# Both ends of the expert stage: an own sequence for the mixer's last steps, padding from two queues, and two sets of empty rows for spare blocks

### What does this kernel compute?

```python
# x: 16 batches x 512 tokens x 256 channels; modulation rows of the batch: mod = silu(c) @ wmod
h = layernorm(x) * (1 + ca) + sa
x = x + ga * hgrn(h)             # projections, causal conv of 4 taps, recurrence, RMS, output product
h = layernorm(x) * (1 + cb) + sb
rn = layernorm(h) * ln_gamma + ln_beta
probs = softmax(rn @ gate_w.T)   # 8 experts
rw, sel = top_k(probs, 2)
y[e] = gelu(h @ w1[e].T) @ w2[e].T        # 256 -> 512 -> 256, every expert
x = x + gb * sum(rw[k] * y[sel[k]])
```

### Which lines change?

- The last batch's `h2` rows have a buffer of their own (`h2_last`), in a part of the arena that the mixer no longer uses. Their normalisation moves from step 16 to the end of step 15 on ScalarE.
- Steps 15 to 17 have sequences of their own on VectorE and GpSimd. VectorE takes over from GpSimd the shift of `h2`, the residual sum and the low part of the last expert weights; the last rows are scaled and shifted in four pieces each. On GpSimd the deviations stand between other pieces of the scatters.
- `slots_b` has two buffers, in all steps.
- SyncE loads the last batch's gain rows in step 15, and the scale and shift rows behind them.
- Half of the 8 padding copies are issued by ScalarE, half by SyncE; the Gelu table is loaded before the barrier.
- There are two sets of empty rows in `sorted_x` and two sets of rows behind `out`; spare blocks take them in turn, and `until` counts filled blocks only.

```diff
-        slots_b = place(at, [2 * J], I32)
+        slots_b = [place(at, [2 * J], I32) for _ in range(2)]
+        other_tag = place(at, [SUB, 2])
+        h2_last = place(at, [J, ROW])
...
+        def final(n):
+            return isinstance(n, int) and n == B - 1
+        def rows_of(n, parity):
+            return h2_last if final(n) else h2[parity]
...
             @block.sync (step)
+                    if has(b) and not final(b):
+                        scale_rows()
                     if has(c):
                         x1_ok.wait(sp, c)
                         sp.dma_start(out[...], X[...]).then_inc(stored, 16)
+                        if not final(c):
+                            scattered.wait(sp, c - 2)
+                            gain_rows(h2[1 - s], c)
+                    if final(b):
+                        u_lo.wait(sp, b)
+                        ssq_ok.wait(sp, b)
+                        gain_rows(h2_last, b)
+                        scale_rows()
...
                 sp.dma_start(sorted_x[E * REGION:E * REGION + BLK, :].rearrange("(s p) c -> p s c", p=P),
                              padding).then_inc(padded, 16)
+                spare = sorted_x[E * REGION + BLK:E * REGION + 2 * BLK, :].rearrange("(s p) c -> p s c", p=P)
+                sp.dma_start(spare[:, :, 0:TOKEN], padding[:, :, 0:TOKEN]).then_inc(padded, 16)
+                sp.dma_start(spare[:, :, TOKEN:PICK + 1], other_tag).then_inc(padded, 16)
+                sp.dma_start(spare[:, :, P1:ROW], padding[:, :, P1:ROW]).then_inc(padded, 16)
...
-                for e in range(E):
+                for e in range(0, E, 2):
                     first = sp.value_load(free_i[0:1, e:e + 1], min_val=0, max_val=E * REGION - BLK)
                     sp.dma_start(sorted_x[bass.ds(first, BLK), :].rearrange("(s p) c -> p s c", p=P),
                                  padding).then_inc(padded, 16)
...
             @block.gpsimd (step)
+                    if final(b):
+                        rms_in.wait(pool, b)
+                        nc.gpsimd.tensor_tensor(rms, v4, minus_half[:], ALU.pow).then_inc(rms_ok.sem, 1)
+                        scatter_begin(h2[s], range(0, 2))
+                        rstd(c, moments3, mv3, v3, var3, r3, rstd3)
+                        scatter(h2[s], range(2, 4))
+                        rstd(b, moments2, mv2, v2, var2, r2, rstd2)
+                        scatter(h2[s], range(4, 2 * J))
+                        return
+                    if final(c):
+                        scatter_begin(h2[s], range(0, 3))
+                        rstd(c, moments3, mv3, v3, var3, r3, rstd3)
+                        scatter(h2[s], range(3, 2 * J))
+                        return
+                    if final(d):
+                        scatter_begin(h2_last, range(2 * J))
+                        return
...
             @block.scalar (step, then its end)
+                    if final(b):
+                        off2_ok.wait(act, b)
+                        rstd2.wait(act, b)
+                        for j in range(J):
+                            normalise(j, b, h2_last)
...
+                nc.scalar.preload_act_table(ACT.Gelu)
+                act.wait_ge(padding_ok, 2 + 2 * SUB)
+                act.wait_ge(free_ok, 1)
+                for e in range(1, E, 2):
+                    first = act.value_load(free_i[0:1, e:e + 1], min_val=0, max_val=E * REGION - BLK)
+                    act.dma_start(sorted_x[bass.ds(first, BLK), :].rearrange("(s p) c -> p s c", p=P),
+                                  padding).then_inc(padded, 16)
...
             @block.vector (step)
-                        scattered.wait(dve, d - 1)
-                        nc.vector.tensor_copy(slots_b, slots_f).then_inc(slot_ok.sem, 1)
+                        scattered.wait(dve, d - 2)
+                        nc.vector.tensor_copy(slots_b[s], slots_f).then_inc(slot_ok.sem, 1)
...
+                    def last_h2():
+                        cs_in.wait(dve, c)
+                        for j in range(J):
+                            normed2.wait(dve, c, j + 1)
+                            nc.vector.tensor_tensor(h2_last[:, j, 0:C], h2_last[:, j, 0:C], mod_cs[:, 1],
+                                                    ALU.mult).then_inc(last_scaled, 1)
+                        for j in range(J):
+                            dve.wait_ge(last_scaled, j + 1)
+                            nc.vector.tensor_tensor(h2_last[:, j, 0:C], h2_last[:, j, 0:C], mod_cs[:, 0],
+                                                    ALU.add).then_inc(h2_ok.sem if j == J - 1 else last_shifted, 1)
...
+                    if final(b):
+                        product_u()
+                        softmax()
+                        route()
+                        variance()
+                        scale_h2()
+                        shift_h2()
+                        statistics3()
+                        attend()
+                        residual()
+                        statistics2()
+                        nc.vector.memset(padding, 0.0).then_inc(zeroed, 1)
+                        offset2()
+                        pick()
+                        fill_padding()
+                        return
+                    if final(c):
+                        softmax()
+                        route()
+                        last_h2()
+                        statistics3()
+                        last_low_weights()
+                        pick()
+                        return
+                    if final(d):
+                        softmax()
+                        route()
+                        return
...
+                table_link(nc.vector.tensor_scalar(spare_i, spare_i, 1, None, ALU.bitwise_and))
+                table_link(nc.vector.tensor_copy(spare_f, spare_i))
...
-                nc.vector.tensor_scalar(from_row, row[0:1], float(E * REGION), None, ALU.min).then_inc(table_ok, 1)
+                table_link(nc.vector.tensor_scalar(row, row, float(E * REGION), None, ALU.min))
+                nc.vector.scalar_tensor_tensor(from_row, spare_f[0:1], float(BLK), row[0:1], ALU.mult,
+                                               ALU.add).then_inc(table_ok, 1)
...
-                until_link(nc.vector.tensor_tensor(done_f, done_f, spare_f, ALU.add))
```

More of the change, by code:

```diff
@@ L80, in build @@
         mod_rows = nc.dram_tensor("mod_rows", [B, 4 * C], F32, kind="Internal").ap()
-        sorted_x = nc.dram_tensor("sorted_x", [E * REGION + BLK, ROW], F32, kind="Internal").ap()
+        sorted_x = nc.dram_tensor("sorted_x", [E * REGION + 2 * BLK, ROW], F32, kind="Internal").ap()
         X = sb("X", [P, TILES, C])
@@ L429, in build @@
         free_i = place(at, [E], I32)[0:1]
+        assert at[0] >= 2 * 2 * M * HW // 2
+        h2_last = place(at, [J, ROW])
+        assert at[0] <= mixer_end - J * C - M * T
         assert at[0] <= EXPERT_WORDS
@@ L433, in build @@
         done_f, spare_f = place(at, [BLOCKS]), place(at, [BLOCKS])
+        spare_i = place(at, [BLOCKS], I32)
         done_i = place(at, [2, BLOCKS], I32)[0:1]
@@ L439, in build @@
         zeroed, free_ok = sem("zeroed"), sem("free_ok")
+        last_scaled, last_shifted = sem("last_scaled"), sem("last_shifted")
         dve_settled, pool_settled = sem("dve_settled"), sem("pool_settled")
@@ L511, in step, with scale_rows @@
                                      ).then_inc(ga_in.sem, 16)
-                    if has(b):
+                    def scale_rows():
                         h2_ok.wait(sp, b - 1)
@@ L518, in step, with gain_rows @@
                                      ).then_inc(cs_in.sem, 16)
+                    def gain_rows(rows, k):
+                        gain_in.wait(sp, k - 1)
+                        sp.dma_start(rows[:, :, GAIN:ROW],
+                                     mod_rows[bass.ds(k, 1), 3 * C:4 * C].unsqueeze(1).to_broadcast([P, J, C])
+                                     ).then_inc(gain_in.sem, 16)
+                    if has(b) and not final(b):
+                        scale_rows()
                     if has(c):
@@ L532, in _ @@
                 steps(sp, step, ahead=4, behind=2)
-                sp.wait_ge(padding_ok, 3)
+                sp.wait_ge(padding_ok, 2 + 2 * SUB)
                 sp.dma_start(sorted_x[E * REGION:E * REGION + BLK, :].rearrange("(s p) c -> p s c", p=P),
                              padding).then_inc(padded, 16)
-                sp.dma_start(out[N:N + BLK, :].rearrange("(s p) c -> p s c", p=P), padding[:, :, 0:C]
-                             ).then_inc(stored, 16)
+                spare = sorted_x[E * REGION + BLK:E * REGION + 2 * BLK, :].rearrange("(s p) c -> p s c", p=P)
+                sp.dma_start(spare[:, :, 0:TOKEN], padding[:, :, 0:TOKEN]).then_inc(padded, 16)
+                sp.dma_start(spare[:, :, TOKEN:PICK + 1], other_tag).then_inc(padded, 16)
+                sp.dma_start(spare[:, :, P1:ROW], padding[:, :, P1:ROW]).then_inc(padded, 16)
+                for n in range(2):
```

(146 more changed lines are left out.)

5 lines of the change are left out of this document (removed).

### What does the profiler show before the change?

One profiled execution on the slowest core, in us unless ns is written; L12 is line 12 of the kernel. 1 busy time (PEld: TensorE's weight loads), 2 busy tenths in 40 slices (PEclk: granted clock), 3 DMA queues, 4 the chain that ended last, 5 costly groups with the idle time before them and its releaser, 6 DMA issues. The chain is left out here.

```text
span 1034.0 us, 24327 instructions
## 1 busy us (share of the span) xinstructions
PE 855.4 (83%) x6272; PEld 632.4 (61%) x6273; DVE 723.5 (70%) x2256; ACT 400.5 (39%) x705; POOL 559.6 (54%) x445
## 2 busy tenths in 40 slices
PE   5798977968888788878871149999999999999993
PEld 3355544545454444545451139888899999999892
DVE  4568887867777878787874426776776777777672
ACT  3365546535563545545541022323233333333230
POOL 1034565675558655685566605555655555555563
PEclk9799998998888989899985569999999999999997
DMA  4201445334543455435455656777777777767673
GB/s 143 90 26 48 132 148 158 131 121 147 148 142 117 138 147 158 147 113 127 128 161 162 229 192 124 143 129 146 132 147 140 140 143 135 145 131 147 129 126 46
DMA packets 107374, 138.43 MB, mean 134 GB/s; under 512 B 9920, under 2 KB 92352, under 8 KB 107344
## 3 DMA queue, kind: packets, MB, share of 16 engines
q0 software_dynamic: 30688, 52.45, 23.9%
q1 hardware_dynamic: 57344, 66.74, 23.9%
q10 hardware_dynamic: 19312, 18.91, 6.3%
HBM read 72.15 MB, written 65.90 MB: 134 GB/s over the span
## 5 line engine op out<-in xcount | busy, mean ns | idle before, releaser
L1106 POOL DMA_INDIRECT out_x<-arena x142 | 229.1, 1614 | 205.5 <-DMA out_x<-arena 85.5
L1250 PE MATMUL bank<-WEH,arena 128*128 x568 | 154.9, 273 | 1.0 <-DVE arena L1192 1.0
L1234 PE MATMUL bank<-arena,WEH 128*128 128x256 f16 x568 | 155.5, 274 | 0.0
L1235 PE MATMUL bank<-arena,WEH 128*128 128x256 f16 x568 | 155.5, 274 | 0.0
L1236 PE MATMUL bank<-arena,WEL 128*128 128x256 f16 x568 | 155.4, 274 | 0.0
L567 POOL DMA_INDIRECT sorted_x<-arena x128 | 128.1, 1001 | 49.8 <-issue 35.2
L1252 PE MATMUL bank<-WEH,arena 128*128 x568 | 154.8, 273 | 0.0
L1251 PE MATMUL bank<-WEL,arena 128*128 x568 | 154.8, 273 | 0.0
L939 PE MATMUL bank<-arena,WFH 128*128 128x512 f16 x256 | 102.7, 401 | 36.9 <-DVE arena L818 36.9
L1147 ACT ACTIVATE arena<-bank 128x512 f32<-128x512 f32 x142 | 82.6, 596 | 120.4 <-PE bank L1236 94.8
L572 POOL TENSOR_TENSOR arena<-arena,minus_half 128x4 f32<-128x4 f32 x16 | 30.9, 1928 | 159.6 <-DVE arena L804 159.6
(11 more groups left out here) (186 smaller groups left out, 1937.7 us busy)
## 6 DMA issues: line engine op xcount, KB each, us to landing
arena<-sorted_x ACTq DMA_DIRECT2D x71, 260.0 KB
arena<-sorted_x SPq DMA_DIRECT2D x71, 256.0 KB
X<-in_x SPq DMA_DIRECT2D x16, 512.0 KB, 10.5
arena<-in_w SPq DMA_DIRECT2D x16, 512.0 KB, 3.4
out_x<-X SPq DMA_DIRECT2D x16, 512.0 KB, 5.3
arena<-mod_rows SPq DMA_DIRECT2D x16, 512.0 KB, 10.2
sorted_x<-arena SPq DMA_DIRECT2D x9, 516.0 KB, 6.3
arena<-mod_rows SPq DMA_DIRECT2D x16, 256.0 KB, 4.5
```

Source lines behind the costliest of these rows:

```text
L1106: pool.indirect_dma_start(out, bass.IndirectOffsetOnAxis(ap=index[s][:, t:t + 1], axis=0), yo[s][:, t], None, compute_op=ALU.add).then_inc ...
L1234: nc.tensor.matmul(dst, WEH[:, cols], xh[s][:, m], start=m == 0, stop=False)
L1235: nc.tensor.matmul(dst, WEH[:, cols], xl[s][:, m], start=False, stop=False)
L1250: nc.tensor.matmul(dst, gh[r][:, f, tok], WEH[:, cols], start=f == 0, stop=False)
```

### How fast was the old version?

| | us |
|---|---|
| median of 3 runs | 1035.41 (1030.34 to 1036.13) |
| profiled execution | 1035.75, span 1034.0 |
| TensorE busy | 855.4 (83% of the span) |
| VectorE busy | 723.5 (70%) |
| GpSimd busy | 559.6 (54%) |
| ScalarE busy | 400.5 (39%) |

### What was expected?

Idle TensorE at the mixer's end and in the last scatters was what mattered, the expert stage between keeping it full. Terms: 15 - 2 + 6 = 19 us, slightly more if scale rows come in time, giving 1015 us; range 1008 to 1024.

### Did it help?

The kernel now needs 1.0% less time.

The kernel with the change takes 1025.22 us (median of 20, 1021.03 to 1031.66) against 1036.08 us (median of 20) for the kernel before: ratio 0.990, 95% interval 0.9883 to 0.9918, so 8.5 to 12.1 us less. Forecast were 1015 us, some 20 us less than the time before, and a range of 1008 to 1024.

A forecast was written before the change was run, and what follows sets the result against it.

The forecast's parts named there:

- The last batch's own sequence: Mixer end: own rows let normalising start near 549, scores near 563, slots near 568.5 instead of 583.6, 15 us earlier.
- The late load of the scale rows: Mixer end: the last scale rows' load, with one load now waiting in front, may take back 1 to 4 us.
- From the slots on everything: Padding copies and last scatters behind the slots: bound by bandwidth, so the block moves forward whole.
- a second queue: Padding behind the last slots: issuing the copies on two queues gives at most 1 us.
- The tail: Kernel end: with alternate empty rows the last spare block's scatter starts near 1019.5 instead of 1025.6, 6 us less.
- the two ends: Mixer's last steps and last scatters, where TensorE idles; the expert stage between stays full, so gains at either are kept.

### Why was the prediction wrong?

The kernel became faster, as forecast, but by 10.9 us instead of some 20, and lies outside the range. The main cause: in the mixer's last steps GpSimd stood still for 9.7 us between two scatters, and an operation that VectorE needed for the last batch's routing stood behind it. Point by point:

- **The last batch's own sequence was to bring its slots 15 us earlier, less 2 for a late load.** This is the term that failed. The step in it: the scores near 563 us, and then softmax and routing alone, about 5 us, up to the slots near 568.5; nothing was put down for a wait between them. From VectorE's first product of the last full step to the last slots the kernel before took 56.9 us; with the change three profiles with the same code up to the scores show 48.3, 50.0 and 49.8 us, so 7 to 8.6 us less. GpSimd stopped for 9.7 to 10.8 us before the 114th indirect DMA of the run. The last deviation stood behind that scatter and was ready 3 us after the scores (568.2 and 565.3 us), which themselves came 2 us later than forecast. With the deviation moved ahead of these scatters the stretch fell to 44.4 us.
- **Where the stop comes from.** The kernel before had it at the same count, 3.63 us long, and it was in its timeline, unread. In all eight profiles GpSimd resumed 2 to 3 us after the last packet of its queue; why it empties its queue at that count isn't shown. The change put the stop where the queue was full: four scatters of batch 13 and one of batch 14 had been issued, and from 550 to 554 us the queue moved nothing, while the load of one DRAM row for 128 partitions ran at 87 GB/s with the DMA engines 95% busy. With the last batch's two such loads left out (its rows and gains then wrong, so this only prices them) the stop fell to 5.4 us, the stretch to 44.1 us, and the ratio to the kernel before to 0.983, against 0.990 with them; on the same chip that is 1021.0 us against 1025.9 us of the kernel that has the loads and one queue for the padding. So these loads cost some 5 us of the 7 that the mixer's end fell short by (13 forecast, 6 measured with the other end put back). It isn't only that they land late: the scale rows, issued first, landed in time, and the stretch stayed at 50.1 us. How a load holds the other queue isn't shown; the queue was as empty beside batch 14's load, with the engines 41.5% busy. The Trainium skill ("DMA: Bandwidth & Descriptors", section "Queues, rings and completion order") says that each DMA engine takes packets in turn from the queues that have work. This trace shows no such turns in 550 to 554 us: four scatters were issued and their queue had no packet. Whether their descriptors had reached the queue by then it doesn't tell.
- **The late load of the scale rows was to cost 1 to 4 us.** The wait is there, 3.1 us, but issuing this load first removed the wait and no time that is seen (ratio 0.989), since the stop grew to 11.3 us and ended later than the scores.
- **From the slots on everything was to move forward whole, a second queue giving at most 1 us.** Right: 24.6 us before, 25.3 after, and 25.0 with one queue and the table load back behind the barrier, with the DMA engines full in both (365 and 369 GB/s). The bytes bind this stretch. That is also why moving the deviation ahead of the scatters gave nothing: slots at least 4 us earlier, but the scatters pushed back made this stretch 4.1 us longer.
- **The tail was to give 6 us.** Right in the profile: 17.5 us before, 11.6 after, and 16.4 with one set of empty rows. The last block's scatters start 3 us behind TensorE's end, as forecast. By the times, putting one set back costs 4.4 us (ratio to the kernel before 0.9942, against 0.990 with two sets; the intervals overlap a little).
- **The range allowed for nothing but the two ends.** In seven profiles with the change or a variant of it the last full step begins anywhere from 524.5 to 535.9 us (median 528.4), against 526.7 in the one profile of the kernel before, and the expert stage lasts 407.2 to 411.4 us. The stage's differences stand in its ordinary blocks, ahead of the spare ones. A single profile of each kernel could not have told 3 us; whether the mixer's loop lost 1 or 2 us by the change isn't shown.

### What carries over to other kernels?

Before costing a reordered sequence on GpSimd, look for its gaps marked "issue" in the profile, count the indirect DMAs ahead of each, and ask what will be in its queue when that count is reached in the new order. An operation that others wait for should not stand behind such a scatter; but where the next stretch is bound by bytes, moving scatters into it only moves the time. Loads that read one row for all partitions are better kept away from scatters that someone waits for: leaving two of them out gave 5 us here, though no kernel was tried that keeps them and issues them elsewhere with the same gain.

### What did the runs show of the hardware?

- GpSimd stops at the 114th and again at the 247th indirect DMA of the execution in the kernel before and after alike. In all eight profiles the first stop ends 2 to 3 us after its queue has emptied. It is 3.63 and 3.78 us long where only the scatter just issued was in the queue, and 5.40 to 11.25 us where more had been issued and not yet moved.
- A load of one DRAM row (512 KB written) for 128 partitions moves 78 to 87 GB/s, whether it keeps the DMA engines 39% busy (562 to 566 us in the kernel before), 41.5% (540 to 544 us after) or, with a store and the copies issued behind it, 95% (550 to 554 us after). What makes the difference wasn't tried. The padding copies and scatters together move up to 379 GB/s (585 to 590 us in the kernel after).
- Beside such a load GpSimd's queue had no packet in 540 to 544 and in 550 to 554 us of the kernel after, with three and four scatters issued by their ends; in 552 to 556 us of the kernel without the last batch's loads the same queue moved 1.30 MB.
